# Layer 1: the last 26 keys of four heads share a transposed tile, probabilities evicted by pair, new places; tiles between the layers widened to 128 columns

**Trace summary.** One profiled execution on the slowest core, in us unless ns is written; L12 is line 12 of the kernel. 1 busy time (PEld: TensorE's weight loads), 2 busy tenths in 40 slices (PEclk: granted clock), 3 DMA queues, 4 the chain that ended last, 5 costly groups with the idle time before them and its releaser, 6 DMA issues.

```text
span 1275.6 us, 27587 instructions
## 1 busy us (share of the span) xinstructions
PE 1219.0 (96%) x8323; PEld 1088.9 (85%) x8323; DVE 875.9 (69%) x2868; ACT 727.4 (57%) x2515; POOL 756.2 (59%) x1437
## 2 busy tenths in 40 slices
PE   3989999999999959899999999999999999999996
PEld 2689999999999944389999999999999999999995
DVE  3768777777777624866776676777677677767764
ACT  1366666666666624166665655666566566656662
POOL 5257878878877750034645655664665566466556
PEclk8989999999999989999999999999999999999999
DMA  8034222222121122320001100101110010011000
GB/s 229 34 123 147 68 67 68 60 69 72 52 75 59 51 102 87 46 67 1 20 16 34 35 10 26 35 21 40 49 34 10 26 34 16 20 34 34 10 9 34
DMA packets 44846, 64.56 MB, mean 51 GB/s; under 512 B 14773, under 2 KB 17077, under 8 KB 44701
## 3 DMA queue, kind: packets, MB, share of 16 engines
q1 hardware_dynamic: 41580, 62.56, 15.9%
q10 hardware_dynamic: 3121, 0.25, 0.2%
HBM read 44.76 MB, written 18.04 MB: 49 GB/s over the span
## 4 chain that ended last, share of the span: by engine, by line
PE 56%; POOL 0%; DVE 0%; ACT 0%; DMA 0%; POOLq 0%; issue 0%
PE bank L188 15%; PE bank L190 15%; PE bank L189 15%; PE bank L1084 7%; PE bank L1052 2%; PE bank L1095 1%; PE bank L1094 1%; PE bank L1045 1%; DMA ring_l<-x_dram 0%; DVE ring_l L1232 0%; DVE xT_low_l L1189 0%; POOLq L239 0%; ACT L1157 0%; POOL ring_l L1301 0%; POOL ring_l L1305 0%
## 5 line engine op out<-in xcount | busy, mean ns | idle before, releaser
L1276 POOL TENSOR_TENSOR normed_l<-probs_l,inv_l 128x256 f32<-128x256 f32 x384 | 235.4, 613 | 352.3 <-DVE inv_l L1216 346.5
L1157 ACT ACTIVATE probs_l<-bank,least_l 128x154 f32<-128x154 f32 x768 | 291.1, 390 | 6.9 <-DVE least_l L1204 3.6
L1140 ACT ACTIVATE probsT_high_l<-bank 128x384 fp32r<-128x384 f32 x384 | 189.2, 493 | 145.3 <-PE bank L1084 144.2
L1220 DVE TENSOR_TENSOR probsT_low_l<-bank,probsT_high_l 128x384 fp32r<-128x384 f32 x384 | 211.3, 550 | 45.4 <-ACT probsT_high_l L1140 44.3
L188 PE MATMUL bank<-xT_high_l,wq_high 128*128 128x256 f32 x768 | 232.6, 303 | 4.0 <-DVE xT_low_l L1189 4.0
L190 PE MATMUL bank<-xT_high_l,wq_low 128*128 128x256 f32 x768 | 217.4, 283 | 0.0
L189 PE MATMUL bank<-xT_low_l,wq_high 128*128 128x256 f32 x768 | 217.1, 283 | 0.0
L1209 DVE CUSTOM_DVE_ANT_0 bank<-bank,mask 128x154 f32<-128x154 f32 x512 | 152.2, 339 | 67.1 <-PE bank L190 67.1
L1084 PE MATMUL bank<-ident,normed_l 128*128 128x128 f32 x1152 | 187.9, 272 | 0.0
L188 PE MATMUL bank<-wo_high,catT_high_l 128*128 128x512 f32 x384 | 161.2, 420 | 2.5 <-DVE ring_l L1232 2.5
L1084 PEld LDWEIGHTS bank<-ident,normed_l 128*128 128x128 f32 x1152 | 144.7, 140 | 20.4
(11 more groups left out here) (197 smaller groups left out, 2928.2 us busy)
## 6 DMA issues: line engine op xcount, KB each, us to landing
fresh<-in_x_dram SPq DMA_DIRECT2D x32, 256.0 KB, 2.8
ring_l<-in_x_dram SPq DMA_DIRECT2D x32, 256.0 KB, 3.0
x_dram<-out_l SPq DMA_DIRECT2D x32, 256.0 KB, 2.1
ring_l<-x_dram SPq DMA_DIRECT2D x32, 256.0 KB, 2.8
y_dram<-ring_l SPq DMA_DIRECT2D x32, 256.0 KB, 2.0
room<-in_W_qkv_dram SPq DMA_DIRECT2D x3, 1024.0 KB, 12.7
room<-in_Wk_dram SPq DMA_DIRECT2D x1, 2048.0 KB, 8.4
room<-in_Wv_dram SPq DMA_DIRECT2D x1, 2048.0 KB, 8.0
```

The lines of the kernel that those rows point to most:

```text
L1140: nc.scalar.activation(pt[0][:, n % 2, :, P * j:P * j + P], by_chunk(PT[it.nth % 2], 3), ACT.Copy).then_inc(s["pt_high"], 1)
L1157: last = nc.scalar.activation(probs[:, it.nth % PROBS, SECOND * h:SECOND * h + KEYS], S[it.nth % 2][:, KEYS * h:KEYS * h + KEYS], ACT.Exp, ...
L1220: nc.vector.tensor_tensor(low, by_chunk(PT[it.nth % 2], 3), high.bitcast(F32), ALU.subtract).then_inc(s["pt_split"], 1)
L1276: nc.gpsimd.tensor_tensor(y[:, 0:2 * P].rearrange("p (h k) -> p h k", h=2), mains, by.unsqueeze(2).to_broadcast([P, 2, MAIN]), ALU.mult)
```

**Timings so far.**

| what | value |
|---|---|
| time, median of 3 runs | 1279.38 us (1278.38 to 1279.41) |
| profiled execution, own time | 1277.37 us |
| its span | 1275.6 us |
| busy share PE, PEld, DVE, ACT, POOL | 96%, 85%, 69%, 57%, 59% |
| mean granted clock of TensorE | 0.986 of full speed |
| layer 0, between the layers, layer 1 (by the traces' lines) | to about 500 us, about 500 to 560 us, from there to the end |
| ACT busy in 800 to 1000 us | 121.83 us of 200 |
| DVE busy in 800 to 1000 us | 141.32 us of 200 |
| mean of one: `PH` of 128x384, ACT | 493 ns |
| mean of one: `PL` of 128x384, DVE | 550 ns |
| mean of one: 128x256 eviction (`OH`, ACT; `OL`, DVE) | 386 ns; 418 ns |
| mean of one: 128x512 in layer 1 (`XH`, ACT; `XL`, DVE) | 598 ns; 685 ns |

**Task.**

```python
# 2 x 2048 tokens of 512; context of 154 keys for each batch. Layer 0: 8 heads of 64, layer 1: 16 heads of 64.
def layer0(x, ctx):
    x = x + mha(norm(x), norm(ctx))            # softmax over 154 keys
    U = (norm(x) @ W_in.T + b_in) @ Bmat       # 64 states
    states = scan(lambda s, u: silu(s @ A.T) + u, U)   # over the 2048 tokens
    return x + states @ Cmat + mod
def layer1(Q, K):                              # K = V = ctx
    scores = where(mask == 0, -inf, q @ k.T / 8)
    return norm(softmax(scores) @ v @ Wo + bo + Q) * gamma + beta
```

**Patch.** In layer 1 a unit has two transposes (`PT`, main keys of the two heads), both tiles of a pair go into one bank, and one `PH` and one `PL` of 128x512 evict it. The left-over keys of two pairs (four heads, 32 columns each) are normalised once into `rest_normed`; for each two pairs there are two transposes (`PR`), four ScalarE copies of 64x256 (`RH`) and two VectorE subtractions of 64x256 (`RL`). The low half has zeros in its upper 64 rows. Both `PV` of two pairs wait for `RL` and have places 4.4 and 5.1 behind the first pair (before: 3 behind each). The scan's tile `aa` holds its 64 columns twice, and the tile of the left-over context rows goes from 64 to 128 columns, by one more copy. `mask_in` shares the memory of `mask`. Layer 0's places are as they were.

```diff
-PROBS, NORMED, QUERIES, CATS, RINGS = 4, 3, 3, 6, (4, 6)
+PROBS, NORMED, QUERIES, CATS, RINGS, RESTS = 4, 3, 3, 6, (4, 6), 2
 UNIT = (...
-        dict(S=-3.3, M=-2.9, E=-2.5, NR=-1.5, NP=-2.7, PT=0.2, PH=0.1, PL=0.8))
+        dict(S=-3.3, M=-2.7, E=-2.1, NR=-1.5, NP=-3.1, PT=-0.1))
 PAIR = (...
-        dict(Q=-6.5, QE=-6, QL=-5.8, PV=3, OH=2.9, OL=3.8))
+        dict(Q=-6.7, QE=-5.9, QL=-5.7, PH=1.7, PL=2.0))
+DUO = (dict(),
+       dict(PR=2.7, RH=3.4, RL=3.7, PV=(4.4, 5.1), OH=(5.3, 5.8), OL=(5.9, 6.2)))
 QUAD = (...
-        dict(WO=2, each=0.9, RD=4.9))
+        dict(WO=3.3, each=1.0, RD=6.5))
 TILE = (...
-        dict(XT=(-8.7, -8.3), XH=(-8.4, -8.1), XL=(-8, -7.7), LD=(-16.3, -15), SS=(-13.6, -10.6), SD=(-13.8, -10.5), BI=(-3.8, -1.7)))
+        dict(XT=(-9.1, -7.7), XH=(-8.6, -7.5), XL=(-8.1, -7.1), LD=(-15.8, -14.4), SS=(-14.1, -10.9), SD=(-13.0, -10.1), BI=(-4.9, -3.2)))
 DONE = (...
-        dict(RN=0.6, RP=-0.25, RQ=2.25, RS=2.45, RT=4.35, ST=6))
+        dict(RN=1.0, RP=0.35, RQ=2.05, RS=2.35, RT=2.85, ST=3.5))
...
-            aa=sb("aa", [P, STATE], F32),
+            aa=sb("aa", [P, 2 * STATE], F32),
...
-    return nc.scalar.activation(rest[:], x, ACT.Copy)
+    for again in range(rest.shape[2] // (2 * GAP)):
+        last = nc.scalar.activation(rest[:, :, 2 * GAP * again:2 * GAP * (again + 1)], x, ACT.Copy)
+    return last
...
-    ct, ct_rest = sb("cT", [P, KC, CW], F32), sb("cT_rest", [P, KC, 2 * GAP], F32)
+    ct, ct_rest = sb("cT", [P, KC, CW], F32), sb("cT_rest", [P, KC, P], F32)
...
-            nc.tensor.matmul(bank[Z][0:STATE, 0:BATCH * CHUNKS].rearrange("p (b c) -> p b c", b=BATCH), aa[:], moving,
+            nc.tensor.matmul(bank[Z][:, 0:BATCH * CHUNKS].rearrange("p (b c) -> p b c", b=BATCH), aa[:], moving,
...
             elif it.kind == "PT":
...
-                after(pe, s["pt_split"], it.nth - 1)
-                for c in range(3):
-                    last = nc.tensor.transpose(PT[it.nth % 2][:, P * c:P * c + P], normed[:, side, P * c:P * c + P], ident[:])
+                if not quads:
+                    after(pe, s["pt_split"], it.nth - 1)
+                elif j == 0:
+                    after(pe, s["pt_split"], n - 1)
+                for c in range(chunks):
+                    out_cols = BLOCK * c + P * j if quads else P * c
+                    last = nc.tensor.transpose(PT[(n if quads else it.nth) % 2][:, out_cols:out_cols + P], normed[:, side, P * c:P * c + P],
+                                               ident[:])
                 last.then_inc(s["pt_filled"], 1)
+            elif it.kind == "PR":
+                bank = free(it)
+                pe.wait_ge(s["probs_normed"], 2 * TILES * (n + 1))
+                for t in range(TILES):
+                    last = nc.tensor.transpose(bank[:, P * t:P * t + P], rest_normed[:, n % RESTS, t, :], ident[:])
+                last.then_inc(s["rest_filled"], 1)
             elif it.kind == "PV":
...
+                pe.wait_ge(s["pt_split"], k + 1 if quads else TILES * (n + 1))
+                if quads:
+                    pe.wait_ge(s["rest_split"], n + 1)
...
+            elif it.kind == "PH":
+                act.wait_ge(s["pt_filled"], TILES * (n + 1))
+                after(act, s["pv_done"], n - 1)
+                nc.scalar.activation(pt[0][:, n % 2].rearrange("p e c -> p (e c)"), PT[n % 2][:], ACT.Copy).then_inc(s["pt_high"], 1)
+            elif it.kind == "RH":
+                act.wait_ge(s["rest_filled"], n + 1)
+                after(act, s["pv_done"], 2 * (n - RESTS + 1))
+                for o in range(2):
+                    for again in range(2):
+                        last = nc.scalar.activation(rest[0][HD * again:HD * again + HD, n % RESTS, o, :],
+                                                    bank_of["PR", n, 0][HD * o:HD * o + HD, 0:BLOCK], ACT.Copy)
+                last.then_inc(s["rest_high"], 1)
...
+            elif it.kind == "RL":
+                dve.wait_ge(s["rest_high"], n + 1)
+                for o in range(2):
+                    rows = slice(HD * o, HD * o + HD)
+                    last = nc.vector.tensor_tensor(rest[1][0:HD, n % RESTS, o, :], bank_of["PR", n, 0][rows, 0:BLOCK],
+                                                   rest[0][rows, n % RESTS, o, :].bitcast(F32), ALU.subtract)
+                last.then_inc(s["rest_split"], 1)
...
-                rest = x.rearrange("p (h k) -> p h k", h=2)[:, :, MAIN:KEYS]
-                twice = y[:, 2 * P:3 * P].rearrange("p (c h k) -> p c h k", c=2, h=2)[:, :, :, 0:REM]
...
+                tail = x.rearrange("p (h k) -> p h k", h=2)[:, :, MAIN:KEYS]
+                if quads:
+                    after(pool, s["rest_filled"], n // 2 - RESTS + 1)
+                    y = rest_normed[:, n // 2 % RESTS, j, HD * (n % 2):HD * (n % 2) + HD].rearrange("p (h k) -> p h k", h=2)[:, :, 0:REM]
+                    nc.gpsimd.tensor_tensor(y, tail, by.unsqueeze(2).to_broadcast([P, 2, REM]), ALU.mult).then_inc(s["probs_normed"], 1)
```

More of the change, by code:

```diff
@@ L84 @@
 GROUP = KC
-PROBS, NORMED, QUERIES, CATS, RINGS = 4, 3, 3, 6, (4, 6)
-DRAINED = dict(Q="Q_drained", XT="x_split", YT="y_split", SS="SS_drained", U="U_drained", PV="O_split")
+PROBS, NORMED, QUERIES, CATS, RINGS, RESTS = 4, 3, 3, 6, (4, 6), 2
+DRAINED = dict(Q="Q_drained", XT="x_split", YT="y_split", SS="SS_drained", U="U_drained", PV="O_split", PR="rest_split")
 GENERIC = 3
@@ L124, in places @@
             add(at - UNITS * per_block + 1.5, "KL", k)
+        if k % 2 == 0:
+            for kind, off in DUO[layer].items():
+                for j, x in enumerate(off if isinstance(off, tuple) else (off,)):
+                    add(at + x, kind, k // 2, j)
     quad = QUAD[layer]
@@ L466, in _ @@
             elif kind == "aa":
-                last = nc.scalar.activation(keep["aa"][:], x[:, 0:STATE], ACT.Copy)
+                for e in range(2):
+                    last = nc.scalar.activation(keep["aa"][:, STATE * e:STATE * (e + 1)], x[:, 0:STATE], ACT.Copy)
             elif kind == "wprogT":
@@ L697, in scan_and_prepare_layer1 @@
     ones = sb("ones1", [P, 1], F32)
-    mask_in = sb("mask_int", [P, BATCH, KEYS], I32)
+    mask_in = l1["mask"][:].bitcast(I32)
     ends = sb("ends", [STATE, BATCH, CHUNKS], F32)
@@ L912, in _ @@
         step.then(nc.vector.tensor_scalar(l1["nbq"][:], l1["nbq"][:], -SCALE, None, ALU.mult))
-        nc.vector.tensor_scalar(l1["mask"][:], mask_in[:], 0, MASKED, ALU.is_equal, ALU.mult)
+        nc.vector.tensor_scalar(l1["mask"][:], mask_in, 0, MASKED, ALU.is_equal, ALU.mult)
         dve.wait_ge(bv_in, 16 * 2)
@@ L955, in run_layer @@
     cat = [sb(name(f"catT_{x}"), [P, CATS, BLOCK], F32R) for x in ("high", "low")]
-    pt = [sb(name(f"probsT_{x}"), [P, 2, 3, BLOCK], F32R) for x in ("high", "low")]
+    quads = layer == 1
+    chunks = 2 if quads else 3
+    pt = [sb(name(f"probsT_{x}"), [P, 2, chunks, BLOCK], F32R) for x in ("high", "low")]
+    if quads:
+        rest = [sb(name(f"rest_probsT_{x}"), [P, RESTS, 2, BLOCK], F32R) for x in ("high", "low")]
+        rest_normed = sb(name("rest_normed"), [P, RESTS, TILES, P], F32)
     qt = [sb(name(f"qT_{x}"), [P, QUERIES, BLOCK], F32R) for x in ("high", "low")]
     probs = sb(name("probs"), [P, PROBS, PW], F32)
-    normed = sb(name("normed"), [P, NORMED, 3 * P], F32)
+    normed = sb(name("normed"), [P, NORMED, chunks * P], F32)
     least = sb(name("least"), [P, 4, 2], F32)
@@ L972, in run_layer @@
     s = {x: sem(name(x)) for x in (
-        "pads", "gain_in", "tile_step", "tile_stats", "tile_rstd", "tile_normed", "bias_added", "SS_filled", "SS_drained",
+        "pads", "bias_added",
         "XT_filled", "x_high", "x_split", "Q_filled", "q_high", "Q_drained", "scores_ready", "least_ready", "exp_done",
         "inverses", "probs_normed", "pt_filled", "pt_high", "pt_split", "pv_done", "O_high", "O_split",
-        "W_part", "W_drained", "out_step", "out_stats", "out_rstd", "out_normed", "out_pool", "out_ready",
-        "YT_filled", "y_high", "y_split", "U_filled", "U_drained")}
+        "W_part", "W_drained", "out_step", "out_stats", "out_rstd", "out_normed", "out_ready")}
+    s |= {x: sem(name(x)) for x in (
+        ("gain_in", "SS_filled", "SS_drained", "out_pool", "rest_filled", "rest_high", "rest_split") if layer else
+        ("tile_step", "tile_stats", "tile_rstd", "tile_normed", "YT_filled", "y_high", "y_split", "U_filled", "U_drained"))}
     items = places(layer)
@@ L1081, in _ @@
                 pe.wait_ge(s["probs_normed"], it.nth + 1)
-                after(pe, s["pt_split"], it.nth - 1)
-                for c in range(3):
-                    last = nc.tensor.transpose(PT[it.nth % 2][:, P * c:P * c + P], normed[:, side, P * c:P * c + P], ident[:])
-                last.then_inc(s["pt_filled"], 1)
+                if not quads:
[6 more added lines that the diff above has]
+                                               ident[:])
+                last.then_inc(s["pt_filled"], 1)
```

(64 more changed lines are left out.)

**Predicted.** The prediction took layer 1 to be bound by TensorE's matmuls. Transposes -4.5, adjacent groups -1, equal widths between the layers -5 and longer layer ends +2 gave -8.5 us, so 1271 us, range 1262 to 1281.

**Outcome.** The kernel now needs 1.5% less time.

The kernel took 1278.88 us before and 1259.76 us after (medians of 4 runs each, the profiled ones among them; 1259.13 to 1261.65 after): ratio 0.9854, 95% interval 0.9837 to 0.9871, 19.1 us less. The profiled execution after has a span of 1259.8 us, 15.8 us less than the one before.

The account below looks back on a forecast made before the run.

Parts of the forecast that it names:

- TensorE bounds layer 1, and the other engines keep up: Layer 1: TensorE busy all 200 us, so time follows its matmuls; ScalarE gets 0.38 us more per pair in some 5.5 us.
- Two pairs' twelve transposes in four groups cost 1.32 us, the ten in five groups 1.25, so 4.5 us in the 64 double pairs: Layer 1: at 0.08 us per transpose plus 0.09 us per group, 0.07 us saved per double pair, about 4.5 us.
- Another 1 us where transposes of both kinds stand side by side and save a group's price: Layer 1: some PR directly beside a PT may save a group's 0.09 us; 1 us counted for it.
- A change between 64 and 128 columns costs something, 0.15 us for each of 32 steps, 5 us: Between the layers: equal widths of scan step and piece save 0.15 us in each of 32 steps, 5 us.
- The fear that VectorE's splits would take part of the gain back: Between the layers: other chains, VectorE's splits above all, may take back part of the 5 us; no size given.
- The end of the layer gets 2 us longer: Layer's ends: chain PR, RH (four copies, 1.5 us), RL (0.8 us) ahead of the last PV adds 2 us.
- The way to the other side: Layer 1: PV waits for RH and RL, TensorE stalls 0.2 us per double pair, 13 us more, 1289 us; slower: chance 0.14.

**Why the kernel got faster, and why the forecast of 1271 us fell short.**

The measured outcome is 19.1 us less (1278.88 to 1259.76 us). It has two causes, each shown by a run, and one loss. **Main cause: TensorE was the engine that set layer 1's time (200 of 200 us busy), and it issues 128 transposes fewer, at 0.105 us each, 13.4 us.** With layer 1's part alone the kernel took 1268.73 us (the kernel before beside it 1278.15), and the stretch from layer 1's first matmul to its last transpose went from 714.2 to 700.6 us. With 256 transposes added to the changed kernel it took 26.9 us more, which is the price. The new places had nothing to give there: in the kernel before, PE has no wait at all between 560 and 1230 us. **Second: between the layers the scan's matmuls and the pieces beside them have one width now**, 0.34 us less for each of 24 steps, 8.2 us; with that alone the kernel took 1270.36 us (1278.15 before), and the stretch from the first scan matmul to layer 1's first went from 69.1 to 61.3 us. **The loss** is at the end: from the last transpose to the end 24.2 us instead of 19.7. Of these 4.5 us a run gave back 1.7; what makes up the rest was not tested.

Point by point:

- *TensorE bounds layer 1, and the other engines keep up.* Right. It stays at 200 of 200 us busy, with 16.8 us more of ScalarE in 200 us (forecast 0.38 us for 5.5, which is 14 us).
- *Two pairs' twelve transposes in four groups cost 1.32 us, the ten in five groups 1.25, so 4.5 us in the 64 double pairs.* **This is the step that failed.** The forecast read 0.08 us for each transpose and 0.09 us for each group from one row of three transposes and the matmul behind it. One group size cannot tell the two prices apart. Groups of two cost 0.21 to 0.22 us, of three 0.33 and of six 0.66: 0.11 us for each and nothing for the group. The 0.09 us behind the group is the last part of the transposes' own time, which the trace books on the next matmul's row. The term was 4.5 us and is 13.4. The price could have been read in the kernel before. Its merged row of three transposes lasts 0.49 us and a single one 0.27, so the starts lie (0.49 - 0.27) / 2 = 0.11 us apart. And its fp32 scan products of 256 columns follow each other at 0.215 us (two in 0.43 us, where the widths are equal), 0.84 ns for each column, and 128 columns at that rate are 0.107 us. The Trainium skill's page "TensorE: Matmul & The Clock Gate", section "LDWEIGHTS (loading the stationary operand)", gives the load of a stationary tile as P / 1.2 ns for P columns, which for 128 columns is an estimate of 107 ns. The trace's rows for the loads of these transposes last 140 ns each, more than that, while the transposes start 0.11 us apart, which agrees; no run tells whether the load or the column count sets the price.
- *Another 1 us where transposes of both kinds stand side by side and save a group's price.* Without ground, since a group has no price of its own.
- *A change between 64 and 128 columns costs something, 0.15 us for each of 32 steps, 5 us.* The mechanism was right, the size too small. A step with two changes costs 0.34 us more than one with none, and 24 of 32 steps had them; the other 8 stood beside pieces that were 64 wide too. The Trainium skill's page "TensorEngine Tiling (Array Packing)", section "Key Properties", states that a change of tiling mode drains TensorE, without a figure. The cost here, 0.17 us for each change as the mean of two, would fit that; that the 64-column tile is another tiling mode, and that the time is a drain, no run here shows. The fear that VectorE's splits would take part of the gain back did not come true: the stretch got shorter by as much as the steps did.
- *The end of the layer gets 2 us longer.* Right in sign; it was 4.5 us. The four `RH` copies (1.55 us) and two `RL` subtractions (0.86 us) ahead of the last products with the values were as forecast. The products of a second pair and the later output products had been left out of the sum; with the places of the output products and the last normalisation as before the end was 1.7 us shorter.
- *The way to the other side: the longer chain to the values' products stalls TensorE, 1289 us.* It did not happen in the changed kernel, where PE waits 0.4 us in 670 us of layer 1 by the trace. (The forecast spoke of 13 us beyond what is saved, but 1289 us comes out only with the 4.5 + 1 us still taken off.) A stall of this size was close by, though one step further on, at the output products and not at the values' products: with the places of the output products and the last normalisation left as they were, the kernel took 1281.84 us, with weight loads waiting 18.3 us for the low half of the values' output.

With 13.4 for 4.5 + 1, 8.2 for 5 and 4.5 for 2 the forecast's sum is 17.1 us, 1262 us. That is inside the forecast's range, which the measured 1259.76 us left by 2.2 us; the remaining 2 us are within what these comparisons resolve.

**What to carry to other kernels.**

Where TensorE is never idle, price a removed matmul by the distance between starts over groups of at least two sizes, or by what a merged row is longer than a single one. The distance to the next row and the lengthened matmul behind a group do not split into "each" and "for the group". Keep the stationary width equal in stretches where short dependent matmuls alternate with others, even if half the columns are waste. When a change makes a result come later and in pairs, move its consumers in the engine's order too: here the same edit with the output products, their drain and the last normalisation at the old places was 0.2% slower than no edit (1281.84 against 1278.68 us).

**What the runs showed of the hardware that was not expected.**

Two changes between 64 and 128 stationary columns cost TensorE 0.34 us, 0.17 us each as a mean, whichever of the two neighbours is the narrow one (steps of 1.63 against 1.29 us at the same column count). 64 columns are not cheaper or dearer than 128 in themselves: steps of 64 beside 64 and of 128 beside 128 both take 1.29 us. A 128x128 fp32 transpose costs 0.105 to 0.11 us in a full stream at a granted clock of 1.00, though its row lasts 0.27 us.
